# A DLRM tower on one core: new block boundaries, the last block's layers in two parts, and new engine orders

## What was changed

- The blocks become 96, 128, 128, 96 and 64 samples. Only the last one has its weights loaded in two column halves in layers 1 and 2; the block before it now takes whole columns.
- Seven steps instead of eight are paired.
- The split of the 16 spread copies over DVE, ACT and POOL goes from (8, 8, 0) twice, (9, 7, 0) twice and (6, 6, 4) to (9, 7, 0) four times and (5, 6, 5).
- The last block's layer 1 signals after half of its output columns, which go to another PSUM bank; DVE and ACT apply the first relu in two halves, layer 2 multiplies the first half of the contraction while the second half is still being made, and its two output halves lie in different banks, with an activation and a layer 3 matmul each.
- The scheduler's durations are set anew, its list of priority shifts (`FIRST_BY`) is emptied, and a list `HOLD` is added: a job in it is picked as if it could start that many us later.

```diff
 STEPS = len(STEP_AT) - 1
 GROUP = 4
 PAIR = 2
-PAIRED = range(0, 8)
+PAIRED = range(0,7)
 DIRECT = range(STEPS-1,STEPS)
 
 HALF = SLOTS // 2
@@ -45,12 +45,13 @@
 CQ = 4
 H1, H2 = 512, 256
 C1, C2 = H1 // P, H2 // P
-BLOCK_AT = [0,128,256,384,448,512]
+BLOCK_AT = [0,96,224,352,448,512]
 BLOCKS = len(BLOCK_AT) - 1
-TILES1 = [1,1,1,2,2]
-TILES2 = [1,1,1,2,2]
-
-SHARES = [(8, 8, 0), (8, 8, 0), (9, 7, 0), (9, 7, 0), (6, 6, 4)]
+LAST = BLOCKS - 1
+TILES1 = [1,1,1,1,2]
+TILES2 = [1,1,1,1,2]
+
+SHARES = [(9, 7, 0),(9, 7, 0),(9, 7, 0),(9, 7, 0),(5, 6, 5)]
 G_RING = 24
 T_RING = 2
 Z_RING = 3
...
 
             size = block_samples(n)
+            if n == LAST:
+                return l1_half(c // 2, slice(0, P))[:, c % 2]
             if banks(n) == 1:
...
             return p_1[rows, :, 0:2 * size].rearrange("p b (c n) -> p b c n", c=2)
 
+        def l1_half(h, rows):
+
+            bank = p_1[rows, LAST % 2] if h == 0 else p_z[rows, (STEPS - 3) % Z_RING]
+            return bank[:, 0:2 * block_samples(LAST)].rearrange("p (c n) -> p c n", c=2)
+
+        def h1_half(h, rows):
+
+            return h1[rows, LAST % L_RING, 2 * h:2 * h + 2, 0:block_samples(LAST)]
+
         def h1_all(n, rows):
 
             out = h1[rows, n % L_RING, :, 0:block_samples(n)]
...
 
+            if n == LAST:
+                return p_t[:, STEPS % T_RING, 0:block_samples(n)] if m == 0 else p_z[:, (STEPS - 2) % Z_RING, 0:block_samples(n)]
...
                     dve.wait_ge(l2_done, n - L_RING + 1)
                 dve.wait_ge(l1_done, n + 1)
-                nc.vector.tensor_scalar(h1_all(n, slice(0, 64)), l1_all(n, slice(0, 64)),
-                                        0.0, None, ALU.max).then_inc(h1_low_ready, 1)
+                out, source = (h1_half(1, slice(0, 64)), l1_half(1, slice(0, 64))) if n == LAST else (h1_all(n, slice(0, 64)), l1_all(n, slice(0, 64)))
+                nc.vector.tensor_scalar(out, source, 0.0, None, ALU.max).then_inc(h1_low_ready, 1)
+
+            def layer1_first_out():
+
+                dve.wait_ge(l2_done, LAST - L_RING + 1)
+                dve.wait_ge(l1_half_done, 1)
+                nc.vector.tensor_scalar(h1_half(0, slice(0, 64)), l1_half(0, slice(0, 64)),
+                                        0.0, None, ALU.max).then_inc(h1_first_low_ready, 1)
 
             for what, *i in DVE_ORDER:
...
                 if n >= L_RING:
                     act.wait_ge(l2_done, n - L_RING + 1)
                 act.wait_ge(l1_done, n + 1)
-                nc.scalar.activation(h1_all(n, slice(64, 128)), l1_all(n, slice(64, 128)),
-                                     ACT.Relu).then_inc(h1_high_ready, 1)
+                out, source = (h1_half(1, slice(64, P)), l1_half(1, slice(64, P))) if n == LAST else (h1_all(n, slice(64, P)), l1_all(n, slice(64, P)))
+                nc.scalar.activation(out, source, ACT.Relu).then_inc(h1_high_ready, 1)
+
+            def layer1_first_out():
+
+                act.wait_ge(l2_done, LAST - L_RING + 1)
+                act.wait_ge(l1_half_done, 1)
+                nc.scalar.activation(h1_half(0, slice(64, P)), l1_half(0, slice(64, P)),
+                                     ACT.Relu).then_inc(h1_first_high_ready, 1)
...
                 if n >= L_RING:
                     act.wait_ge(l3_done, n - L_RING + 1)
-                act.wait_ge(l2_done, n + 1)
-                for m in range(C2):
-                    last = nc.scalar.activation(h2[:, n % L_RING, m, 0:block_samples(n)], l2_columns(n, m),
-                                                ACT.Relu, bias=b2_sb[:, m:m + 1])
-                last.then_inc(h2_ready, 1)
+                act.wait_ge(*((l2_half_done, 1) if n == LAST else (l2_done, n + 1)))
+                first = nc.scalar.activation(h2[:, n % L_RING, 0, 0:block_samples(n)], l2_columns(n, 0),
+                                             ACT.Relu, bias=b2_sb[:, 0:1])
+                if n == LAST:
+                    first.then_inc(h2_half_ready, 1)
+                    act.wait_ge(l2_done, n + 1)
+                nc.scalar.activation(h2[:, n % L_RING, 1, 0:block_samples(n)], l2_columns(n, 1),
+                                     ACT.Relu, bias=b2_sb[:, 1:2]).then_inc(h2_ready, 1)
 
...
                     if parts(n, 2):
                         pe.wait_ge(z_copied_pool, parts_until(n, 2))
-                    if BLOCK_AT[n + 1] > DIRECT_FROM:
+                    if n == LAST:
                         pe.wait_ge(second_merged, STEPS)
...
                         last = nc.tensor.matmul(l1_columns(n, c)[i:i + rows], w1_sb[:, t, c * P + i:c * P + i + rows],
                                                 z[:, t, BLOCK_AT[n]:BLOCK_AT[n + 1]], start=(t == 0), stop=(t == CQ - 1))
+                if n == LAST and c == 1:
+                    last.then_inc(l1_half_done, 1)
                 if c == C1 - 1:
                     last.then_inc(l1_done, 1)
...
                     pe.wait_ge(h1_low_ready, n + 1)
                     pe.wait_ge(h1_high_ready, n + 1)
-                    if n == BLOCKS - 1:
-                        pe.wait_ge(t_copied, STEPS - T_RING + 1)
-                    elif n >= 1:
+                    if n >= 1:
                         pe.wait_ge(y_ready, n)
                 rows = P // TILES2[n]
                 for c in range(C1):
@@ -673,10 +713,30 @@
                 if m == C2 - 1:
                     last.then_inc(l2_done, 1)
 
+            def layer2_last(h):
+
+                if h == 0:
+                    pe.wait_ge(h1_first_low_ready, 1)
+                    pe.wait_ge(h1_first_high_ready, 1)
+                    pe.wait_ge(t_copied, STEPS - T_RING + 1)
+                else:
+                    pe.wait_ge(h1_low_ready, LAST + 1)
+                    pe.wait_ge(h1_high_ready, LAST + 1)
+                rows = P // TILES2[LAST]
+                for m in range(C2):
+                    for c in range(2 * h, 2 * h + 2):
+                        for i in range(0, P, rows):
+                            last = nc.tensor.matmul(l2_columns(LAST, m)[i:i + rows], w2_sb[:, c, m * P + i:m * P + i + rows],
+                                                    h1[:, LAST % L_RING, c, 0:block_samples(LAST)], start=(c == 0), stop=(c == C1 - 1))
+                    if h == 1:
+                        last.then_inc(l2_half_done if m == 0 else l2_done, 1)
+
             def layer3(n):
 
-                pe.wait_ge(h2_ready, n + 1)
+                pe.wait_ge(*((h2_half_ready, 1) if n == LAST else (h2_ready, n + 1)))
                 for c in range(C2):
+                    if n == LAST and c == 1:
+                        pe.wait_ge(h2_ready, n + 1)
                     last = nc.tensor.matmul(l3_columns(n), w3_sb[:, c:c + 1],
                                             h2[:, n % L_RING, c, 0:block_samples(n)], start=(c == 0), stop=(c == C2 - 1))
                 last.then_inc(l3_done, 1)
...
                 if what == "layer1":
                     layer1(*i)
-                if what == "layer2":
+                if what == "layer2" and i[0] == LAST:
+                    layer2_last(i[1])
+                elif what == "layer2":
                     layer2(*i)
                 if what == "layer3":
...
 TABLE_AT, TABLE_STEP, IDS_AT, IDS_STEP = 3.7, 2.7, 3.4, 2.2
-GATHER_AT, GATHER_STEP, GATHER_STEP_HOT, GATHER_LANDS, GATHER_LANDS_HOT = 3.5, 1.247, 1.405, 1.45, 2.4
-POOL_FREE = 89.8
+GATHER_AT, GATHER_STEP, GATHER_STEP_HOT, GATHER_LANDS, GATHER_LANDS_HOT = 3.5, 1.247, 1.405, 1.95, 2.4
+POOL_FREE = 90.5
 HOT_UNTIL = 48.5
 HANDOVER = 0.13
 HOT_EARLY, HOT_EARLY_FIRST = 0.45, {0: 0.9, 1: 0.1, 2: 0.85, 3: 0.0}
 PAGE, PAGE_AT, WARM_COUNT = 256, 214, 50
 PAGE_TIME = 3.3
-FIRST_BY = {('interact', 13): 12, ('layer2', 0, 1): 3, ('layer3', 2): 8, ('spread_act', 3, 1): 8, ('layer1', 2, 2): 10, ('t_copy', 12): -11, ('interact', 16): -3, ('interact', 10): 10, ('merge', 5): 1, ('layer1', 4, 3): -12, ('layer1', 3, 2): 3, ('interact', 15): 3}
+FIRST_BY = {}
+HOLD = {('layer1', 3, 2): 2.1, ('layer2', 3, 0): 1.1, ('merge', 17): 1.8, ('transpose', 11): 1.5, ('layer1', 3, 1): 0.4, ('t_copy', 5): 2.8, ('y_out', 1): 2.3, ('layer3', 3): 2.2, ('merge', 5): 2.2, ('transpose', 0): -1.0, ('y_out', 0): 2.4, ('layer3', 1): 0.7, ('layer1', 0, 0): 0.3, ('layer2_out', 2): 1.0, ('t_copy', 11): 2.1, ('spread_act', 4, 1): 1.0, ('merge', 8): 2.3, ('layer1', 1, 3): 2.6, ('layer2', 3, 1): 2.5, ('transpose', 12): 1.1, ('interact', 3): 2.6, ('transpose', 17): 1.4, ('transpose', 14): -0.9, ('layer1', 1, 1): 0.5, ('transpose', 16): -0.2, ('interact', 17): 1.3, ('interact', 12): 1.4, ('layer1', 1, 0): -1.3, ('merge', 13): 1.5}
...
-        job(act, 0.18 + 0.0034 * size, [("layer1", n, C1 - 1), ("layer2", n - L_RING, C2 - 1)], "layer1_high", n)
+        if n == LAST:
+            job(dve, 0.28, [("layer1", n, 1), ("layer2", n - L_RING, C2 - 1)], "layer1_low_first", n)
+            job(act, 0.27, [("layer1", n, 1), ("layer2", n - L_RING, C2 - 1)], "layer1_high_first", n)
```

(30 more changed lines are left out.)

## What the kernel has to compute

```python
# r_dense_x (512, 128); ids (512, 26); 26 tables (1000 to 125000, 128), all float32
e = jnp.stack([tbl_f[ids[:, f]] for f in range(26)], axis=1)          # (512, 26, 128)
combined = jnp.concatenate([e, r_dense_x[:, None, :]], axis=1)        # (512, 27, 128)
interact = jnp.einsum('bfd,bgd->bfg', combined, combined)
z = interact[:, TRIU_I, TRIU_J]                                       # 351 pairs i < j
h = jnp.concatenate([z, r_dense_x], axis=1)                           # (512, 479)
h = jnp.maximum(h @ W_top1 + b_top1, 0.0)                             # (512, 512)
h = jnp.maximum(h @ W_top2 + b_top2, 0.0)                             # (512, 256)
y = h @ W_top3                                                        # (512, 1)
```

## Where the time went without the edit

| what | value |
|---|---|
| median of 3 runs | 103.19 us (102.65 to 103.99) |
| the profiled execution, its own time | 103.09 us |
| its span in the profile | 101.2 us |
| granted TensorE clock | 1.00 of full speed, in every stretch |
| PE busy | 95.6 us (95%) |
| DVE / ACT / POOL busy | 71.3 / 59.2 / 68.6 us (70 / 58 / 68%) |
| PE busy in 85 to 90, 90 to 95, 95 to 98, 98 to 101.2 us | 5.00, 3.75, 3.00, 1.04 us |

### Its profile

The page is one execution under the profiler, slowest core; times in us unless marked ns, Lnnn a source line. Parts: engine busy times, 40 slices in busy tenths (PEclk is TensorE's granted clock), DMA queues, the critical chain, the costliest instruction groups (busy, mean ns, idle before and its releaser), DMA issues.

```text
span 101.2 us, 3423 instructions
## 1 busy us (share of the span) xinstructions
PE 95.6 (95%) x1422; PEld 78.8 (78%) x1422; DVE 71.3 (70%) x196; ACT 59.2 (58%) x118; POOL 68.6 (68%) x77
## 2 busy tenths in 40 slices
PE   5999999999999999999999999999999999998691
PEld 2237888888888888888869989999978887885780
DVE  2899999999999999999208999840278107628210
ACT  4294498696599976426350595940649235927242
POOL 6777777778777778877877777777777777704000
PEclk9999999999999999999999999999999999999999
DMA  2989948678798777699852122221212222210000
GB/s 39 279 249 356 351 96 329 202 230 273 172 370 231 250 282 203 144 112 323 239 164 58 52 57 53 57 53 52 58 52 58 52 58 55 52 32 6 0 6 1
DMA packets 6907, 14.44 MB, mean 143 GB/s; under 512 B 2230, under 2 KB 2358, under 8 KB 6877
## 3 DMA queue, kind: packets, MB, share of 16 engines
q1 hardware_dynamic: 4842, 10.02, 33.9%
q0 software_dynamic: 2048, 4.20, 15.0%
q10 hardware_dynamic: 2, 0.00, 0.0%
HBM read 14.22 MB, written 0.00 MB: 140 GB/s over the span
## 4 chain that ended last, share of the span: by engine, by line
PE 76%; DMA 8%; POOL 6%; issue 4%; DVE 3%; ACT 1%; POOLq 0%; ACTq 0%
PE p L582 16%; PE p L588 16%; PE p L654 12%; DMA gathered<-in_table,row_ids 8%; PE p_z L625 8%; PE p_t L598 7%; POOL gathered L381 6%; PE p L693 5%; PE p L671 4%; PE p_z L631 4%; DVE z L284 2%; PE p_z L698 1%; PE p_t L671 1%; ACT h L537 1%; PE p L680 1%
## 5 line engine op out<-in xcount | busy, mean ns | idle before, releaser
L381 POOL DMA_INDIRECT gathered<-in_table,row_ids x64 | 65.3, 1020 | 19.8 <-issue 17.4
L418 DVE TENSOR_SCALAR mask<-hot_shifted 128x512 fp32r<-128x512 f32 x86 | 31.9, 431 | 0.1
L582 PE MATMUL p<-mask,high 128*128 128x512 f32 x86 | 28.0, 407 | 0.0
L588 PE MATMUL p<-mask,low 128*128 128x512 f32 x86 | 27.0, 396 | 0.0
L588 PEld LDWEIGHTS p<-mask,low 128*128 128x128 f32 x86 | 16.4, 191 | 3.6
L582 PEld LDWEIGHTS p<-mask,high 128*128 128x128 f32 x86 | 16.1, 193 | 3.3 <-issue 0.3
L654 PE MATMUL p<-z,w_sb 128*64 128x64 f32 (+1 forms) x224 | 16.7, 248 | 1.4 <-DVE h L453 1.3
L654 PEld LDWEIGHTS p<-z,w_sb 128*64 128x64 f32 (+1 forms) x224 | 15.3, 161 | 2.4 <-DVE z L284 1.5
L510 ACT COPY emb<-p 128x512 f32<-128x512 f32 (+1 forms) x10 | 10.7, 1072 | 10.0 <-PE p L588 9.9
L518 ACT COPY emb<-p_t 128x512 f32<-128x512 f32 (+2 forms) x18 | 9.7, 540 | 10.0 <-PE p_t L598 9.7
L427 DVE TENSOR_TENSOR low<-tab,high 128x512 fp32r<-128x512 f32 (+1 forms) x20 | 14.4, 719 | 0.0
(11 more groups left out here) (49 smaller groups left out, 68.8 us busy)
## 6 DMA issues: line engine op xcount, KB each, us to landing
tab<-in_hot_table SPq DMA_DIRECT2D x5, 512.0 KB, 3.8
hot_raw<-in_hot_ids SPq DMA_DIRECT2D x8, 256.0 KB, 4.9
tab<-in_hot_table SPq DMA_DIRECT2D x3, 640.0 KB, 4.1
w_sb<-in_w SPq DMA_DIRECT2D x6, 256.0 KB
tab<-in_hot_table SPq DMA_DIRECT2D x4, 256.0 KB, 4.0
gathered<-in_table,row_ids POOLq DMA_INDIRECT x64, 3.8
x_sb<-in_x_t SPq DMA_DIRECT2D x1, 256.0 KB, 2.7
z<-in_x_rows SPq DMA_DIRECT2D x1, 128.0 KB
```

The costliest lines, as they stand in the source:

```text
L381: nc.gpsimd.indirect_dma_start(gathered[:, g % G_RING, :], None, table, bass.IndirectOffsetOnAxis(row_ids[:, g:g + 1], 0)).then_inc(gather ...
L418: nc.vector.tensor_scalar(mask[:, m % MASK_RING, :], hot_shifted[:, e % TABLE_RING, :], float(-c), None, ALU.is_equal).then_inc(mask_ready, 1)
L582: nc.tensor.matmul(p_1[:, e % 2, :], high[:, e % TABLE_RING, c * D:(c + 1) * D], mask[:, m % MASK_RING, :], start=(c == 0), stop=False)
L588: nc.tensor.matmul(p_1[:, e % 2, :], low[:, e % TABLE_RING, c * D:(c + 1) * D], mask[:, m % MASK_RING, :], start=False, stop=(c == HC[e] - ...
```

## Measured

The edit cost 6.9% of the run time.

| | before | after |
|---|---|---|
| median | 103.25 us (102.65 to 103.99) | 110.59 us (109.94 to 112.22) |
| the profiled execution: its time, its span | 103.09, 101.2 us | 109.94, 108.1 us |
| TensorE busy | 95.6 us (95%) | 98.0 us (91%) |

The changed kernel is 7% slower: ratio 1.0686, 95% interval 1.0588 to 1.0784. The prediction was 102.0 us, range 100.5 to 103.6. A few executions of three of the kernels ran at a granted clock of 0.984 or 0.985 and took 1.5 to 2% longer; the medians and ranges given hold them, and the differences leave them out, with 110.56 us for the changed kernel, 106.90 us for it without any hold and 107.24 us with six jobs moved.

A forecast was written before the change was run, and what follows sets the result against it. The prediction took TensorE, busy 95% of the span, as the bound, with a chain of the last block's jobs behind the last gather. Gains of 0.15 + 0.2 + 0.5 + 0.35 = 1.2 us gave 102.0 us, range 100.5 to 103.6.

The forecast's parts named there:

- a good filling of TensorE: Bulk: the change moves work more than it removes any; blocks 0 and 2 can start a step earlier, feeding a full TensorE.
- The layers cost about the same whatever the blocks: Layers of five blocks: about the same cost at 128, 128, 128, 64, 64 samples as at 96, 128, 128, 96, 64.
- late work: Block 3's 96 samples, complete only after the last step below 448: about 1.4 us more TensorE work comes late.
- The overlap in the last block: Tail: activation of 0.52 us and layer 3 of 0.39 us each overlap by half, about 0.3 us (0.35 summed).
- The 0.5 us for filling the gap ahead of the last layer 1: Tail: relu in halves frees block 3's layer 2 to fill TensorE's 1.25 us idle gap; 0.5 us net won.
- One step fewer in pairs: Bulk products: paired steps take 0.99 us each, unpaired about 0.88 for 64 records; gives 0.1 to 0.2 us.
- The spread: Tail: DVE has five spread copies, not six; last merge and layer 1 start about 0.2 us sooner, less POOL's fifth copy.
- The route to "slower": Late block 3 work landing behind the last gather: near 104.0 us, over 105.3 only if an order stalls badly; chance 0.06.

## Review

### Why the prediction was wrong

The main cause of the 7.3 us is the order of the jobs, and in it one entry. The prediction took the new orders for a good filling of TensorE, put nothing for them into its sum and priced only what the blocks and the last layers change; this step failed. With the hold of 2.6 us on the products of step 3 left out, and nothing else changed, the kernel took 104.47 us instead of 110.56: 6.1 us, 83% of the loss. The scheduler's own numbers, which can be printed from the two kernels without a run, had said as much: its `plan` ends at 98.4 us in the kernel before, at 104.2 us in the changed one (each with its own durations), and at 98.7 us in the changed one without this entry.

- **How one hold does this.** The held job itself is not what is late: the first layer 1 starts at 61.18 us with the hold and at 61.16 us without, and at 71 us the two are still level. But the scheduler picks greedily (of the jobs whose inputs are planned, the one that can start first), so a small shift at 55 us, where two transposes now go ahead of the held products, makes other jobs win at 70 us. There block 1's last quarter of layer 1 is also held, by 2.6 us. A hold is added to the time at which the job could start now, not to the time at which it became ready, so a ready job loses again at each pick as long as something else can start within 2.6 us. In the changed kernel it lost to a layer 3, two transposes and two products, and ran at 78.45 us; without the hold on step 3 it ran right behind the transpose of 72.97 us. Since the jobs of a kind go in sequence, all of block 2's layer 1 waited with it, and TensorE was busy 8.39 us of the ten between 70 and 80 us, 0.8 of that with blank matmuls, against 10.00 us. This reading of the picks comes from the scheduler's own list and the traces; no run moved that quarter alone. By the scheduler's estimate, leaving out the quarter's hold and keeping that on step 3 ends at 101.3 us, leaving out both at 101.3 too: so that hold does about half of the harm once the other is there, and some good without it.
- **Where it is paid.** Block 2's layer 2 slid behind the last gather, into the last block's layer 1. Its activation, layer 3 and copy of `y` then held up block 3's layer 2, which writes the same PSUM bank, with gaps of 1.08 and 0.44 us on TensorE. With six jobs moved forward in the orders of TensorE and ScalarE (this chain and block 1's copy of `y`) and all holds kept, the kernel took 107.24 us: 3.3 of the 6.1 us are this chain. Most of the other 2.8 us fits the hole between 70 and 80 us (1.6 us idle and 0.8 us of blank matmuls), which no run filled by itself.
- **"The layers cost about the same whatever the blocks": wrong, and the second cause.** The prediction scaled a layer with its samples. With whole columns (128 columns of weights for each matmul) it doesn't: layer 1 takes 0.128 us per record (one fp32 matmul leaves two) at 96 and at 128 samples, 0.125 at 64 (4.0 us for 32). Only in halves, with two matmuls of 64 weight columns each in the place of one, does the time fall: 2.1 us for 64 samples, 3.45 us for 96. So the blocks of 96, 128, 128, 96 and 64 cost 2.3 us more in layer 1 (19.0 against 16.7) and 1.4 us more in layer 2 (4.2 + 4.0 + 0.9 + 0.8 = 9.9 against 6.3 + 1.1 + 1.1 = 8.5), together 3.7 us. All of TensorE's busy time behind 50 us grew by 3.7 us too, with 0.8 us of blank matmuls in it and 0.5 us less in the transposes; without the hold on step 3 and so without blank matmuls it grew by 2.5 us. In the kernel before, putting just the fourth block of 64 into whole columns cost 2.6 us of time. The fourth block alone is 6.1 us of late work instead of 3.4 (4.1 + 2.0 against 2.3 + 1.1), 2.7 us more and not 1.4 as the prediction had it. The scheduler's table had 2.8 us for layer 1 of 96 samples in whole columns, where the chip needs 4.1, and so its own estimate hid this part of the cost. The weight loads fit this: in the layers one of 128 columns takes 192 ns whether 64 or 128 samples follow, one of 64 columns 138 ns. The Trainium skill, "TensorE: Matmul & The Clock Gate", section "LDWEIGHTS (loading the stationary operand)", says that a weight load takes P / 1.2 ns for P columns and not by the contraction. The step from 64 to 128 columns agrees, 54 ns measured against an estimate of 53 from that page; the loads themselves took 138 and 192 ns against its 53 and 107, and no run here varied the contraction.
- **The overlap in the last block: right in kind.** The prediction gave it 0.3 us for activation and layer 3 (0.35 in its sum). With the overlap waited away the kernel was 0.46 us slower, which is rough, and the end of its trace, from the start of the last layer 2 to the last copy of `y`, was 0.34 us longer. The 0.5 us for filling the gap ahead of the last layer 1 can't be seen alone: that gap was 1.25 us before, 1.11 us in the changed kernel, and was filled by half of block 3's layer 2 only where the one hold was left out, and by block 2's layer 2 where the six jobs were moved.
- **One step fewer in pairs: right.** The prediction took 0.1 to 0.2 us off for it; the products of the bulk took 14.6 us (7.2 + 7.4) instead of 14.7 (7.9 + 6.8).
- **The spread: right and worthless.** The prediction had the last layer 1 start 0.2 us sooner for one spread copy less on DVE. DVE's five copies took 1.42 us instead of 1.65, but the last layer 1 no longer hung on the spread: it waited for the last merge, at 95.84 us, because the last step's products ran only at 94.37 us behind half of block 3's layer 1.
- **The route to "slower" was named and priced too low.** The prediction had late TensorE work behind the last gather as its rival, at 104.0 us, over 105.3 us only if an order stalls badly, and gave slower by over 2% a chance of 0.06. An order did stall badly: 110.56 us. The diff held 29 holds for a greedy scheduler, and what such a list yields can't be had from reading its entries. Without its worst entry the kernel lands at 104.47 us, about 1.2 us over the kernel before: there the rival describes what the trace shows, more TensorE work that comes late, and a gap of 1.19 us ahead of block 3's layer 1, which waits for its spread on DVE; how much each is worth no run separates.

### What to carry to other kernels

A list of priorities for a greedy scheduler is judged by the order that it yields, not by its entries: read the end that the scheduler itself works out, before and after, and leave the entries out one at a time after every change of sizes or durations, since here one cost 6.1 us while the other 28 together saved 2.4 us. In a bad order look first at jobs of early blocks that slip behind the last input, where they are paid in full with all their handovers through a shared buffer. And do not scale a small matmul with its moving columns: with 128 weight columns each, 64, 96 and 128 samples took nearly the same time (4.0, 4.1 and 4.1 us for a layer 1), and halves of the columns were nearly twice as fast at 64 (2.1 us).

### What the runs showed of the hardware

- fp32 matmuls with a 128-column weight load follow each other at about 0.125 to 0.13 us per record for 64, 96 and 128 samples; in halves, at 0.033 us per record for 64 samples and 0.054 for 96.
- A weight load record of 128, 64 and 32 columns lasted 192, 138 and 110 ns in the layers and products; the transposes' loads of 128 columns lasted 142 ns.
- TensorE stood still for 1.78 us, from 83.25 to 85.03 us, in a run of like matmuls with no wait in the program between them. This was in the kernel without the hold on step 3 and with the blocks of 96 in halves of the columns; up to there it had 96 more PE instructions (48 matmul and 48 weight load records, layers 1 and 2 of the first block) than the same orders in whole columns, in which the profile shows no such stop. The scheduler in both kernels counts TensorE's instructions in pages of 256. Counted its way, with the instructions that this kernel really has, a page ends within a few instructions of the stop, and the page before it had ended only some 2.6 us earlier. That points to the loading of instructions, but no run moved the end of a page, and most such ends show no stop. The Trainium skill, "Runtime: NRT & Kernel Launch", section "Instruction fetch mechanics", says that instructions are fetched in blocks of 256 while the ones before are executed, and that a crossing is mostly hidden.
